# A gated attention over long histories: four load buffers in place of eight, and one batch of 128 per loop body on TensorE

## The diff under test

The history buffers go from eight to four, so the load of step s waits for the scores and the transposition of the same step of the window before (it waited for the sums two windows back). The columns of g have one set in place of two, of which ScalarE refills one half while the other is in use. The loop body of TensorE, and that of VectorE, covers one window. The sums of a half-window are done in three parts (two, three and one of the six blocks of 32 positions, the rest of 8 positions with the last), and the weights of the second half-window are turned ahead of the third part of the first half. VectorE transposes the rest ahead of the main part. At the end, VectorE places half of the last weights, the two halves of the last sums are turned in one set of matmuls, and the last two windows share one product, one addition and one store.

```diff
-        hist = sb("hist", [P, 2 * STEPS, TILES, PAIRS, L])
+        hist = sb("hist", [P, STEPS, TILES, PAIRS, L])
...
-        g_cols = sb("g_cols", [P, 2, TILES, STEPS * PAIRS, COLS])
+        g_cols = sb("g_cols", [P, TILES, STEPS * PAIRS, COLS])
...
-        csum_t = sb("csum_t", [2 * SQ, P])
+        csum_t = sb("csum_t", [2 * SQ, 2, P])
...
-            def load(chunk, p, s):
-                sp.dma_start(hist[:, p * STEPS + s].rearrange("p t r l -> p (t r l)"),
-                             history[bass.ds(chunk, 1)].rearrange("o p n -> (o p) n")).then_inc(loaded[p][s], 16)
+            def load(chunk, s):
+                sp.dma_start(hist[:, s].rearrange("p t r l -> p (t r l)"),
+                             history[bass.ds(chunk, 1)].rearrange("o p n -> (o p) n")).then_inc(loaded[s], 16)
...
-            for s in range(1, 2 * STEPS):
-                load(s, s // STEPS, s % STEPS)
+            for s in range(1, STEPS):
+                load(s, s)
                 if s == 1:
                     load_masks(0)
-            def window(w, p, masks=None):
-                if masks is not None:
-                    pair, placed = value(masks), value(w - 1)
-                    sp.wait_ge(msk_placed, placed)
-                    load_masks(pair)
+            def window(w, masks=None):
                 for s in range(STEPS):
+                    if s == 2 and masks is not None:
+                        pair, placed = value(masks), value(w)
+                        sp.wait_ge(msk_placed, placed)
+                        load_masks(pair)
                     chunk = value(w * STEPS + s)
-                    if s % 2 == 0:
-                        used = value((w - 2) * 2 + s // 2 + 2)
-                        sp.wait_ge(ctx_done, used)
-                    load(chunk, p, s)
-            with sp.Fori(1, WINDOWS // 2) as k:
-                window(k * 2, 0, k)
-                window(k * 2 + 1, 1)
+                    free = value((w - 1) * STEPS + s + 3)
+                    sp.wait_ge(scored, free)
+                    sp.wait_ge(turned_done, free)
+                    load(chunk, s)
+            window(1, 1)
+            with sp.Fori(1, WINDOWS // 2 - 1) as k:
+                window(k * 2)
+                window(k * 2 + 1, k + 1)
+            window(WINDOWS - 2)
+            window(WINDOWS - 1)
+            sp.wait_ge(out_ready, WINDOWS - 2)
+            sp.dma_start(out[:, 0:B // 2 - P], tgt_t[:, 0:B // 2 - P]).then_inc(out_stored, 16)
             sp.wait_ge(out_ready, WINDOWS - 1)
-            sp.dma_start(out[:, 0:B // 2 - HALF], tgt_t[:, 0:B // 2 - HALF]).then_inc(out_stored, 16)
-            sp.wait_ge(out_ready, WINDOWS)
-            sp.dma_start(out[:, B // 2 - HALF:], tgt_t[:, B // 2 - HALF:]).then_inc(out_stored, 16)
+            sp.dma_start(out[:, B // 2 - P:], tgt_t[:, B // 2 - P:]).then_inc(out_stored, 16)
             sp.wait_ge(out_stored, 32)
...
-            def place_g(w, p):
-                ge(act, scored, (w - 1) * STEPS)
+            def place_g(w, u):
+                n = STEPS * PAIRS // 2
                 for par in range(2):
                     rows = slice(par * D, (par + 1) * D)
                     src = g_all[rows, w * P:(w + 1) * P] if isinstance(w, int) else g_all[rows, bass.ds(w * P, P)]
-                    src = src.rearrange("p (t h n) -> p t h n", t=TILES, h=2)[:, :, par, :]
-                    flat = g_cols[rows, p].rearrange("p t n c -> p t (n c)")
-                    dst = bass.AP(flat.tensor, flat.offset + par * (COLS // 2),
-                                  [flat.ap[0], [STEPS * PAIRS * COLS, TILES], [COLS + 1, STEPS * PAIRS]])
+                    src = src.rearrange("p (t h u n) -> p t h u n", t=TILES, h=2, u=2)[:, :, par, u, :]
+                    flat = g_cols[rows].rearrange("p t n c -> p t (n c)")
+                    dst = bass.AP(flat.tensor, flat.offset + u * n * (COLS + 1) + par * (COLS // 2),
+                                  [flat.ap[0], [STEPS * PAIRS * COLS, TILES], [COLS + 1, n]])
                     last = nc.scalar.copy(dst, src)
                 last.then_inc(g_placed, 1)
...
-            def place_weights(w, u):
-                act.wait_ge(at_done, 2 * w + u + 2)
-                for g in range(GROUPS):
+            def place_weights(w, u, groups=GROUPS):
+                act.wait_ge(at_done, 2 * w + u + 1)
+                for g in range(groups):
...
-                act.wait_ge(scored, w * STEPS + 2 * u + 2)
+                act.wait_ge(scored, w * STEPS + 2 * u + 4)
...
-            def window(w, p, pair):
-                place_weights(w - 1, 1)
+                nc.scalar.copy(csum_t[:, p], ps_turn[0:2 * SQ, 0:P]).then_inc(csum_read, 1)
+            def window(w, pair):
+                last = isinstance(w, int) and w == WINDOWS - 1
                 place_mask(w, pair)
-                if not isinstance(w, int) or 0 < w < WINDOWS - 1:
-                    place_g(w + 1, 1 - p)
                 read_scores(w, 0)
+                if not last:
+                    place_g(w + 1, 0)
                 read_sums(w - 1, 1)
                 place_weights(w, 0)
+                read_scores(w, 1)
+                if not last:
+                    place_g(w + 1, 1)
+                place_weights(w, 1, GROUPS // 2 if last else GROUPS)
                 read_csum(w - 1)
-                read_scores(w, 1)
                 read_sums(w, 0)
...
-            def turn(k, p, s):
-                w = k * 2 + p
-                dve.wait_ge(loaded[p][s], (k + 1) * 16)
+            def turn(w, s):
+                dve.wait_ge(loaded[s], (w + 1) * 16)
                 ge(dve, ctx_done, 2 * w + s // 2)
+                nc.vector.transpose(turned_rest[:, s], hist[:, s, :, :, MAIN:L])
                 nc.vector.transpose(turned[:, s].rearrange("p n j c -> p n (j c)"),
-                                    hist[:, p * STEPS + s].rearrange("p t r l -> p (t r) l")[:, :, 0:MAIN]).then_inc(turned_done, 1)
-            def turn_rest(p, s):
-                nc.vector.transpose(turned_rest[:, s], hist[:, p * STEPS + s, :, :, MAIN:L]).then_inc(rest_done, 1)
-            def add_target(w):
-                dve.wait_ge(product_done, w + 2)
-                at = slice(w * HALF, (w + 1) * HALF) if isinstance(w, int) else bass.ds(w * HALF, HALF)
-                nc.vector.tensor_tensor(tgt_t[:, at], ps_out[:, 0:HALF], tgt_t[:, at], ALU.add).then_inc(out_ready, 1)
-            def window(k, p):
+                                    hist[:, s].rearrange("p t r l -> p (t r) l")[:, :, 0:MAIN]).then_inc(turned_done, 1)
+            def add_target(w, n=1):
+                dve.wait_ge(product_done, w + 3)
+                at = slice(w * HALF, (w + n) * HALF) if isinstance(w, int) else bass.ds(w * HALF, HALF)
+                nc.vector.tensor_tensor(tgt_t[:, at], ps_out[:, 0:n * HALF], tgt_t[:, at], ALU.add).then_inc(out_ready, 1)
+            def window(w):
...
-            window(0, 0)
-            window(0, 1)
-            with dve.Fori(1, WINDOWS // 2) as k:
-                for p in range(2):
-                    window(k, p)
-            add_target(WINDOWS - 2)
-            add_target(WINDOWS - 1)
+            window(0)
+            window(1)
+            with dve.Fori(2, WINDOWS) as w:
+                window(w)
+            dve.wait_ge(at_done, 2 * WINDOWS)
+            for g in range(GROUPS // 2, GROUPS):
+                rows = slice(g * SQ, (g + 1) * SQ)
+                last = nc.vector.tensor_scalar(w_all[rows, 1, :, :, g].rearrange("p j t r -> p (j t) r"),
+                                               ps_at[rows, 0:(JS + 1) * SQ].rearrange("p (n r) -> p n r", r=8), 0.0, None, ALU.max)
+            last.then_inc(last_placed, 1)
+            add_target(WINDOWS - 2, 2)
...
-            def score(k, p, s):
-                pe.wait_ge(loaded[p][s], (k + 1) * 16)
+            def score(w, s):
+                pe.wait_ge(loaded[s], (w + 1) * 16)
                 u, i = s // 2, s % 2
-                if s == 0:
-                    pe.wait_ge(g_placed, k * 2 + p + 1)
+                if i == 0:
+                    pe.wait_ge(g_placed, w * 2 + u + 1)
...
-                sum_main(u, range(0, JS // 2))
-            def sum_second(w, u):
-                sum_main(u, range(JS // 2, JS))
-                pe.wait_ge(rest_done, w * STEPS + 2 * u + 4)
+                sum_main(u, range(0, 2))
+            def sum_second(u):
+                sum_main(u, range(2, 5))
+            def sum_third(u):
+                sum_main(u, range(5, JS))
...
-                pe.wait_ge(att_ready, w * 2 + u + 2)
+                pe.wait_ge(att_ready, w * 2 + u + 1)
...
-            def turn_sums(w, u):
-                pe.wait_ge(sums_read, 2 * w + u + 3)
-                ps = ps_turn[u * SQ:(u + 1) * SQ, 0:P].rearrange("c (m r) -> c m r", r=8)
+            def turn_sums(w):
+                pe.wait_ge(sums_read, 2 * w + 4)
+                ps = ps_turn[0:2 * SQ, 0:P].rearrange("c (m r) -> c m r", r=8)
```

(189 more changed lines are left out.)

## The computation

```python
Q = target_item @ W_q                                  # 2048 x 128
K = jnp.einsum('bld,da->bla', history_sequence, W_k)
V = jnp.einsum('bld,da->bla', history_sequence, W_v)
scores = jnp.einsum('ba,bla->bl', Q, K) / SCALE
scores = scores * mask[:, 0, :].astype(scores.dtype)
attention = jax.nn.relu(scores)                        # no softmax
out = jnp.einsum('bl,bla->ba', attention, V)
out = out @ W_o + target_item                          # 2048 x 64
```

## Baseline

| | before |
|---|---|
| device time, median of 3 | 272.95 us (272.85 to 273.21) |
| profiled execution: time, span | 273.47 us, 271.7 us |
| TensorE matmul busy | 235.8 us (87%) |
| VectorE busy | 236.4 us (87%) |
| ScalarE, GpSimd busy | 93.3 us (34%), 85.0 us (31%) |
| granted TensorE clock | 1.0 throughout |
| DMA: bytes, mean over the span | 107.90 MB, 397 GB/s |
| DMA in the slices between start and end | 417 to 434 GB/s |
| share of the history loads in the chain that ended last | 72% |

### Profiler output for the unedited kernel

The page is one execution under the profiler, slowest core; times in us unless marked ns, Lnnn a source line. Parts: engine busy times, 40 slices in busy tenths (PEclk is TensorE's granted clock), DMA queues, the critical chain, the costliest instruction groups (busy, mean ns, idle before and its releaser), DMA issues.

```text
span 271.7 us, 13256 instructions
## 1 busy us (share of the span) xinstructions
PE 235.8 (87%) x5908; PEld 155.9 (57%) x5908; DVE 236.4 (87%) x150; ACT 93.3 (34%) x272; POOL 85.0 (31%) x165
## 2 busy tenths in 40 slices
PE   4769879999989999899888998899889989899985
PEld 3435646766555656565555655556556665556563
DVE  6759998999999998999989998999989999999950
ACT  4630424334133434314233432324343331333331
POOL 9011051423415151331505142150515134051510
PEclk9999999999999999999999999999999999999999
DMA  6999999999999999999999999999999999999610
GB/s 208 417 425 430 426 423 418 424 422 425 430 421 434 424 422 426 424 428 428 422 434 424 426 421 425 426 430 432 424 424 422 428 420 429 428 430 428 279 74 7
DMA packets 11385, 107.90 MB, mean 397 GB/s; under 512 B 1392, under 2 KB 2800, under 8 KB 3312
## 3 DMA queue, kind: packets, MB, share of 16 engines
q1 hardware_dynamic: 11088, 107.22, 94.0%
q10 hardware_dynamic: 288, 0.55, 0.6%
HBM read 107.24 MB, written 0.52 MB: 397 GB/s over the span
## 4 chain that ended last, share of the span: by engine, by line
DMA 72%; PE 20%; SPq 3%; issue 2%; ACT 1%; DVE 0%; ACTq 0%
DMA hist<-history 72%; PE ps_c L379 9%; PE ps_score L371 8%; SPq L115 2%; ACT w_all L244 1%; PE ps_at L406 1%; PE ps_out L434 1%; PE ps_c L395 1%; SPq L128 0%; PE ps_turn L423 0%; SPq L120 0%; ACT sums L258 0%; SPq L124 0%; SPq L123 0%; PE ps_turn L416 0%
## 5 line engine op out<-in xcount | busy, mean ns | idle before, releaser
L318 DVE STREAM_TRANSPOSE turned<-hist 128x3072 f32<-128x3072 f32 x63 | 212.8, 3378 | 22.8 <-DMA hist<-history 20.9
L371 PE MATMUL ps_score<-hist,g_cols 128*32 128x200 f32 x2048 | 99.9, 335 | 16.3 <-DMA hist<-history 14.8
L379 PE MATMUL ps_c<-turned,w_all 128*32 128x256 f32 x1584 | 98.5, 380 | 4.4 <-ACT w_all L244 4.3
L371 PEld LDWEIGHTS ps_score<-hist,g_cols 128*32 128x32 f32 x2048 | 61.4, 109 | 43.4 <-DMA hist<-history 26.5
L379 PEld LDWEIGHTS ps_c<-turned,w_all 128*32 128x32 f32 x1584 | 51.3, 110 | 37.0 <-issue 13.2
L244 ACT ACTIVATE w_all<-ps_at 32x224 f32<-32x224 f32 x132 | 45.9, 348 | 19.3 <-PE ps_at L406 18.1
L181 POOL TENSOR_TENSOR att<-raw,msk_rest 128x32 f32<-128x32 f32 x32 | 8.1, 253 | 99.7 <-ACT raw L251 99.6
L251 ACT COPY raw<-ps_score 128x200 f32<-128x200 f32 x32 | 10.4, 325 | 67.5 <-PE ps_score L371 67.4
L258 ACT COPY sums<-ps_c 128x320 f32<-128x320 f32 x33 | 14.0, 425 | 37.3 <-PE ps_c L395 37.3
L406 PE MATMUL ps_at<-const,att 128*32 128x32 f32 x1848 | 23.2, 199 | 3.5 <-issue 1.4
L406 PEld LDWEIGHTS ps_at<-const,att 128*32 128x32 f32 x1848 | 19.4, 110 | 7.8 <-issue 4.2
(11 more groups left out here) (47 smaller groups left out, 79.7 us busy)
## 6 DMA issues: line engine op xcount, KB each, us to landing
hist<-history SPq DMA_DIRECT2D x63, 1600.0 KB, 18.9
hist<-history SPq DMA_DIRECT2D x2, 800.0 KB, 7.7
msk<-mask SPq DMA_DIRECT2D x8, 200.0 KB, 18.9
out<-tgt_t SPq DMA_DIRECT2D x1, 480.0 KB, 2.6
tgt_t<-target_t ACTq DMA_DIRECT2D x1, 448.0 KB, 4.0
w_s<-weights SPq DMA_DIRECT2D x1, 128.0 KB, 2.6
const<-consts ACTq DMA_DIRECT2D x1, 85.0 KB, 2.7
tgt_t<-target_t SPq DMA_DIRECT2D x1, 64.0 KB, 3.7
```

Of the source, the lines that this page charges most:

```text
L318: nc.vector.transpose(turned[:, s].rearrange("p n j c -> p n (j c)"), hist[:, p * STEPS + s].rearrange("p t r l -> p (t r) l")[:, :, 0:MAI ...
L371: op = nc.tensor.matmul(ps_score[u][t * COLS:(t + 1) * COLS, 0:L], g_cols[:, p, t, s * PAIRS + r, :], hist[:, p * STEPS + s, t, r], start= ...
L379: nc.tensor.matmul(ps_c[u][t * COLS:(t + 1) * COLS, 0:CU], w_all[:, u, j, t].rearrange("p g r -> p (g r)"), turned[:, 2 * u:2 * u + 2, t * ...
```

## Measured

The kernel needs nearly the same time, 0.25% less.

The changed kernel takes 271.98 us (median of ten, 271.41 to 272.60) against 272.76 us for the kernel before in ten runs beside it. The ratio taken from the runs is 0.9975, with a 95% interval of 0.9966 to 0.9985: 0.68 us faster, 0.41 to 0.93 us.

The account below looks back on a forecast made before the run. The prediction took the history loads to bound the kernel, with only the tail left to gain: 0.75 us saved before the last sums, about 0.2 us given back, net -0.55 us, so 272.4 us, range 271.2 to 274.0.

Parts of the forecast that it names:

- the gain in the tail: After the last load, near 258.2 us: a 13.5 us tail was to shrink by a net 0.55 us.
- nothing in the middle: Middle of the run: it keeps its time, and shorter waits of TensorE there are worth nothing.
- Four buffers do not make the loads pause: Middle loads: two loads, some 7 us of transfer, are still ahead of each new one, so halving buffers causes no pause.
- VectorE's lag costs nothing: Each window's first transpose: a lag near 1.1 us, regained in the window and covered by the spare 7 us.
- The last sums start 0.75 us sooner: Tail: last sums start near 263.3 rather than 264.05 us, with two engines placing the last weights, 0.7 us each.
- the weights are turned about 0.5 us earlier: Tail, before the last weights are placed: their turning was to come about 0.5 us earlier than before.
- The wider end gives back 0.2 us: End of the tail: wider turning, a product of 128 columns and a store twice as large cost about 0.2 us.
- The pauses that would have made 277 us: Strongest opposing case: VectorE's lag grows, loads pause some 0.3 us in each of 15 windows; chance of slower 0.21.

## Looking back

### Why the prediction was right, and where its sum was off

The prediction was 272.4 us, 0.55 us less, with the gain in the tail (from the start of the last scores, which is when the last load has landed, to the end) and nothing in the middle. The measured gain is 0.68 us (0.41 to 0.93). The main cause is that VectorE and ScalarE share the placing of the last weights: they take 0.71 and 0.80 us side by side in place of ScalarE's 1.43 us. That part alone, put into the kernel before, gave 271.98 us against 272.78 us, ratio 0.9975, the ratio of the whole change; taking that part alone out of the changed kernel brought the tail back to 13.49 us, where the kernel before has 13.44 us. In time that second test is weaker: with ScalarE alone placing the changed kernel took 272.21 us, ratio 0.9988 (0.9974 to 1.0002), a smaller rise than the tail's.

- **Four buffers do not make the loads pause: right.** The forecast was that each load still has others ahead of it in the queue, so that the middle keeps its time. The DMA share there is 1.01 at 425 GB/s before and 1.01 at 429 GB/s after, and from the landing of step 20 of the loads, which count from 0 to 63, to the last landing both kernels take 167.76 us. With eight buffers put back beside two windows per body the time was 272.11 us, and with four 272.16 us. From issue to landing a load takes 11.5 us, three times the 3.84 us from one landing to the next, so it still waits for two others, and a few microseconds of later release are invisible. The Trainium skill, in "DMA: Bandwidth & Descriptors", section Specifications, gives a fabric ceiling of 435 GB/s and an HBM limit of about 358 GB/s per core. The trace, at 425 to 429 GB/s with one core at work, agrees with the first and stands above the second.

- **VectorE's lag costs nothing: right, and nearly to size.** The forecast was a lag near 1.1 us per window, as the sums free the transposed copy later, regained within the window. From the third window on, the first transposition of each window starts 0.91 to 0.93 us after its load has landed, and that of the fourth step 0.02 to 0.03 us after. (The waits for the sums, 19.7 us in 16 times, are 1.23 us each, since they begin before the landing.) With the weights turned behind the third part of the sums these waits vanish, and the loads end no sooner. They lie off the path: the buffers are freed with time to spare.

- **The last sums start 0.75 us sooner: mis-sized, it was 1.29 us.** After the last scores they start at 5.79 us before and at 4.50 us now. That the weights are turned about 0.5 us earlier was right: their placing starts 3.65 us after the last scores, and 4.22 us before. But the prediction let VectorE end its last transposition only 4.0 us after the last scores, with a lag of some 0.4 us, and the third part of the sums run to 4.9 us. In fact the lag is gone by the last step: the transposition ends at 3.55 us, 0.10 us ahead of the placing, and the third part has been issued by 4.5 us. Sharing the placing is 0.72 us of the 1.29 us, from the kernel before with that part alone (5.07 us); turning the weights ahead of the third part is 0.31 us, from the changed kernel with them turned behind it (4.81 us); the remaining 0.26 us came with the rest of the new order, which no run took apart. By the traces, a product of 0.66 us no longer stands between the last scores and the turning, and 0.43 us more of the sums does.

- **The wider end gives back 0.2 us: mis-sized, it was 0.64 us.** From the start of the last sums to the end of the span it took 7.65 us before and takes 8.29 us now. 0.45 us of that is the turning of the sums: 0.96 us from its first matmul to the copy behind it before, 1.41 us now. Before, one half had been turned while TensorE waited for the weights, and only the other, 32 columns wide, was left; now both come at the end, 64 columns wide. The product, the addition and the store are the rest. This term was off by 0.44 us and the last by 0.54 us the other way, so they nearly cancelled. That the net of 0.65 us in the tail came close to the 0.55 us forecast is luck in the sizes, though the place and the mechanism were right.

- **The pauses that would have made 277 us did not come**, for the reason of the first point, and because VectorE's lag does not grow: it stays at 0.91 to 0.93 us at the start of each window to the end of the run.

What stays open: the two traces differ by 1.9 us, and 1.25 us of that is an earlier end of the loads, which is there when step 20 lands and does not change after it. The timed runs do not bear it out in that size. Subtracting each kernel's tail from its median leaves 259.2 to 259.4 us for six of seven kernels; the exception is the changed kernel with ScalarE alone placing, at 258.7 us. Most of the 1.25 us is therefore scatter of single executions: the kernel before and the same kernel with the last weights on two engines, alike up to their last weights, have landed step 20 at 90.46 and 89.84 us. But the three kernels with one window per loop body have the smaller remainders, 0.28 us on average, and three instruction packets (16,384 bytes each) ahead of that step where the four others have six. So a contribution of a few tenths of a microsecond from the shorter loop body can neither be shown nor excluded.

### What to carry to other kernels

In a kernel whose loads never pause, shorter waits between them win nothing, as here; look behind the last load for one engine doing a job in series while another has just fallen idle, and split it. While the queue still held three loads, the number of buffers and the order of the middle changed nothing that these runs could show, so they may be chosen for memory or simplicity. Work pulled out of a wait and merged into a later step is no longer free: here that cost 0.45 us of the 1.29 us won ahead of it.

### What the runs showed of the hardware

The moment at which the last load lands scatters from execution to execution by more than the whole effect: over seven kernels the last scores start between 256.51 and 258.77 us, and the changed kernel's ten times span 1.19 us. The traces' marks of landing show where it is made: step 20 has landed at 88.73 to 90.92 us, and the 43 steps behind it take 167.71 to 167.81 us in every kernel.

In the middle one load follows another at 3.84 us in all kernels, but the sixteen parts of one load land over 2.9 us in the kernel before and 2.0 us in the changed one (1.9 to 2.9 us in all seven). These spreads form within about the first twenty loads, and then stay. In the kernel before, the spread grew from 1.3 to 2.9 us at one transfer in the first 17 us. The Trainium skill, in "DMA: Bandwidth & Descriptors", section "Two DMAs through the same engine are not ordered", says that nothing orders DMAs across the 16 engines; a spread that persists agrees with it. The spread alone does not set the end: with 2.7 us of it (weights turned later) and with 1.9 us (eight buffers) the last scores start at 257.56 and 257.50 us.

A likely maker of both, the scatter and the spread, shows in the traces, though no run tested it. An instruction packet of 16,384 bytes took 0.88 to 1.11 us, where the median packet of history took 0.48 us. In the seven traces the spread grows fourteen times by 0.12 us or more from one load to the next, and each time an instruction packet had started at most 6.1 us before the landing. All packets of that size that fall among the loads start within the first 78 us, before the part that takes the same time in every kernel.

One pair of traces is thus no measure of a half-microsecond gain here: divide each trace at the last landing, and compare the parts.
